# A vision tower's linear attention: the gate projected with channels on the partitions

**Profile.** One profiled execution on the slowest core, in us unless ns is written; L12 is line 12 of the kernel. 1 busy time (PEld: TensorE's weight loads), 2 busy tenths in 40 slices (PEclk: granted clock), 3 DMA queues, 4 the chain that ended last, 5 costly groups with the idle time before them and its releaser, 6 DMA issues.

```text
span 8522.9 us, 196620 instructions
## 1 busy us (share of the span) xinstructions
PE 7813.3 (92%) x64514; PEld 6704.7 (79%) x64514; DVE 5979.0 (70%) x17885; ACT 3952.8 (46%) x10882; POOL 4105.5 (48%) x8964
## 2 busy tenths in 40 slices
PE   6999999999999999999999999999999999999998
PEld 5777877778777787877787778777777777787777
DVE  5777667676777776767767777677676776776765
ACT  3444444444444444444444444444444444444443
POOL 3454544444444544545444445444454544444543
PEclk8999989999999999999999999999999999999998
DMA  1111111011111110111111101111111111111110
GB/s 44 20 15 20 17 18 20 15 20 17 19 19 18 19 20 15 20 17 18 20 17 18 20 15 20 17 18 20 15 20 20 15 21 17 18 20 16 20 17 12
DMA packets 948121, 159.32 MB, mean 19 GB/s; under 512 B 918869, under 2 KB 931958, under 8 KB 946776
## 3 DMA queue, kind: packets, MB, share of 16 engines
q1 hardware_dynamic: 947160, 146.25, 10.4%
HBM read 82.57 MB, written 63.62 MB: 17 GB/s over the span
## 4 chain that ended last, share of the span: by engine, by line
PE 69%; DVE 18%; issue 7%; DMA 4%; ACT 2%; DVEq 0%; POOL 0%; SPq 0%; ACTq 0%; POOLq 0%
PE bank L509 27%; PE bank L426 7%; PE bank L609 5%; PE bank L435 5%; PE bank L479 5%; PE bank L393 4%; DVE yc L1264 2%; DVE l_ L1318 2%; PE bank L543 2%; DMA inverses<-inv 2%; PE bank L492 2%; DMA xc<-inverses 2%; PE bank L499 2%; ACT xn L851 1%; DVE y L1340 1%
## 5 line engine op out<-in xcount | busy, mean ns | idle before, releaser
L1040 POOL TENSOR_TENSOR l<-l_,mask 98x392 f32<-98x392 f32 x512 | 485.4, 948 | 1750.5 <-DVE l_ L1318 1750.5
L509 PE MATMUL bank<-xn,lt 128*98 128x98 f32 x8192 | 936.4, 259 | 220.0 <-issue 182.7
L1264 DVE SCALAR_TENSOR_TENSOR yc<-bank,conv_w,yc 128x193 f32<-128x193 f32 (+2 forms) x3072 | 1089.2, 409 | 23.6 <-ACT yc L785 23.6
L509 PEld LDWEIGHTS bank<-xn,lt 128*98 128x98 f32 x8192 | 885.3, 175 | 253.7 <-issue 190.8
L1340 DVE TENSOR_TENSOR y<-bank,mask 98x392 f32<-98x392 f32 x1024 | 575.3, 562 | 584.9 <-PE bank L509 584.4
L1057 POOL TENSOR_TENSOR inv_tmp<-lanes,inv 63x12 f32<-63x12 f32 (+5 forms) x3072 | 868.2, 283 | 220.7
L1060 POOL TENSOR_TENSOR inv<-inv,inv_tmp 63x12 f32<-63x12 f32 (+5 forms) x3072 | 813.2, 265 | 240.8
L426 PE MATMUL bank<-hT,w_qkv 128*128 128x196 f32 x4096 | 872.5, 361 | 0.0
L785 ACT ACTIVATE yc<-bank,conv_w 128x196 f32<-128x196 f32 x1024 | 377.9, 420 | 932.3 <-PE bank L426 930.8
L867 ACT ACTIVATE w_<-bank,small_c 98x256 f32<-98x256 f32 x512 | 242.5, 474 | 1169.5 <-PE bank L509 1169.5
L426 PEld LDWEIGHTS bank<-hT,w_qkv 128*128 128x128 f32 x4096 | 749.6, 210 | 0.0
(11 more groups left out here) (172 smaller groups left out, 18638.4 us busy)
## 6 DMA issues: line engine op xcount, KB each, us to landing
xT<-in_x SPq DMA_DIRECT2D x64, 588.0 KB, 3.8
inverses<-inv SPq DMA_DIRECT2D x256, 96.5 KB
xc<-inverses SPq DMA_DIRECT2D x256, 96.5 KB
out<-out_t SPq DMA_DIRECT2D x64, 196.0 KB
h_kept<-h SPq DMA_DIRECT2D x64, 196.0 KB
blocks<-lc SPq DMA_DIRECT2D x256, 48.2 KB
lanes<-blocks SPq DMA_DIRECT2D x256, 48.2 KB
w_qkv<-in_w_qkv SPq DMA_DIRECT2D x1, 2048.0 KB
```

The costliest lines, as they stand in the source:

```text
L509: mm = pe.matmul(into[0:C, h_ * w:(h_ + 1) * w], lhsT(h_), rhs(h_), start=True, stop=True)
L1040: nc.gpsimd.tensor_tensor(l14[:, c], l_[:], over(mask[:, LOWER, :], QH, 1), ALU.mult).then_inc(sem["l14_ready"], 1)
L1264: V.scalar_tensor_tensor(yc[:, tile, late:], bank[4 + half][:, r * T:(r + 1) * T - late], w, yc[:, tile, late:], ALU.mult, ALU.add).then_i ...
```

**Starting point.**

| what | value |
|---|---|
| median time of 3 runs | 8497.95 us (8480.84 to 8499.97) |
| the profiled execution | 8524.7 us, span 8522.9 us |
| TensorE matmuls (PE) busy | 7813.3 us, 92% |
| weight loads (PEld) busy | 6704.7 us, 79% |
| VectorE (DVE) busy | 5979.0 us, 70% |
| ScalarE (ACT) busy | 3952.8 us, 46% |
| GpSimd (POOL) busy | 4105.5 us, 48% |
| mean granted TensorE clock | 0.942 of full |
| chain that ended last | PE 69%, DVE 18%, issue 7%, DMA 4%, ACT 2% |

**Reference program.**

```python
mixed_qkv = hidden_states @ W_qkv
z = (hidden_states @ W_z).reshape(b_, t_, HV, DV)
...
mixed_qkv = _causal_conv_silu(mixed_qkv, conv_w)
...
var = jnp.mean(o * o, axis=-1, keepdims=True)
o = o * jax.lax.rsqrt(var + EPS) * norm_w * jax.nn.silu(z)
return o.reshape(b_, t_, V_DIM) @ W_out
```

**Patch.** The gate's projection puts 128 channels on the partitions and the 196 tokens in the columns, with w_z as the loaded weights. The tiles zt and zs take that layout. GpSimd's product zc is gone: gated multiplies the output by the norm's scale alone, and the gate is multiplied in after the transpose, as VectorE reads the transposed output from PSUM. ScalarE's read_ogT is gone; VectorE's stands behind the second convolution in slots 0 and 1, and behind to_state in slots 2 and 3. TensorE's order isn't changed.

```diff
@@ -186,7 +186,7 @@
         th = sb("th", [128, CT, T])
         vb = sb("vb", [128, 2, T])
         sq = sb("sq", [128, 2, T])
-        zt = sb("zt", [C, NC, QH * DH])
+        zt = sb("zt", [128, 2, T])
         ss = sb("ss", [C, NC, QH])
         sse = sb("sse", [C, NC, QH])
         rn = sb("rn", [C, NC, QH])
...
@@ -199,7 +199,7 @@
         l14 = sb("l14", [C, NC, QH, C])
         lc = sb("lc", [C, NAX, BK])
         qk = sb("qk", [128, NP, 2, T])
-        zs = sb("zs", [C, NP, NC, QH, DH])
+        zs = sb("zs", [128, NP, 2, T])
         rqh = sb("rqh", [C, NP, NC, QH])
         rq2 = sb("rq2", [C, NP, NC, QH])
         gam = sb("gam", [C, NP, 2, NC, QH])
...
@@ -228,8 +228,7 @@
         o = sb("o", [C, NC, QH, DH])
         osq = sb("osq", [C, NC, QH, DH])
         oss = sb("oss", [C, 4, NC, QH])
-        zc = sb("zc", [C, NC, QH, DH])
-        ogT = sb("ogT", [128, NP, 2, NC, C])
+        ogT = sb("ogT", [128, NP, 2, T])
 
         upto, above, eye = (mask[:, k, :] for k in (UPTO, ABOVE, EYE))
         below, halves = small_c[0:C, 0:1], small_c[:, 1:3]
...
@@ -430,10 +429,10 @@
             def project_z(b, p, c):
                 if c == 0 and not is_first(b, p):
                     pe.wait_ge(sem["rv_ready"], before(b, p, "rv_ready", 2))
-                if True:
-                    for k in range(KD):
-                        mm = pe.matmul(bank[6][0:C, c * QH * DH:(c + 1) * QH * DH], hT[:, k, c * C:(c + 1) * C],
-                                       w_z[:, k, p * QH * DH:(p + 1) * QH * DH], start=(k == 0), stop=(k == KD - 1))
+                tile = 2 * p + c
+                for k in range(KD):
+                    mm = pe.matmul(bank[6][:, c * T:(c + 1) * T], w_z[:, k, tile * 128:(tile + 1) * 128],
+                                   hT[:, k, :], start=(k == 0), stop=(k == KD - 1))
                 if c == NC - 1:
                     mm.then_inc(sem["z_psum"], 1)
 
...
@@ -807,7 +806,7 @@
                 if not is_first(b, p):
                     act.wait_ge(sem["zs_ready"], before(b, p, "zs_ready", 1))
                 act.wait_ge(sem["z_psum"], value(b, "z_psum", p + 1))
-                nc.scalar.activation(zt[:], bank[6][0:C, :].rearrange("p (c n) -> p c n", c=NC), ACT.Tanh, scale=0.5
+                nc.scalar.activation(zt[:], bank[6][:, 0:2 * T].rearrange("p (r n) -> p r n", r=2), ACT.Tanh, scale=0.5
                                      ).then_inc(sem["ztanh_ready"], 1)
 
             def read_sums(b, p):
...
@@ -881,13 +880,6 @@
                 act.wait_ge(sem["o0_ready"], value(b, "o0_ready", p + 1))
                 act.wait_ge(sem["o1_ready"], value(b, "o1_ready", p + 1))
                 nc.scalar.activation(osq[:], o[:], ACT.Square).then_inc(sem["osq_ready"], 1)
-
-            def read_ogT(b, p):
-                act.wait_ge(sem["ogT_psum"], value(b, "ogT_psum", p + 1))
-                nc.scalar.activation(ogT[:, p],
-                                     bank[7][:, 0:2 * NC * C].rearrange("p (r c n) -> p r c n", r=2, c=NC), ACT.Copy
-                                     ).then_inc(sem["ogT_ready"], 1)
-
 
             def read_turned(b, dst, psum, ready):
                 act.wait_ge(sem[psum], value(b, psum))
...
@@ -949,18 +941,12 @@
                     tanh_conv(*a, 0)
                     tanh_z(*a)
                     square_qk(*a)
-                if is_head:
-                    read_ogT(b, p - 1)
-                if is_tail:
-                    read_ogT(b - 1, NP - 1)
                 read_u1(b, p, 0)
                 if a:
                     read_sums(*a)
                 read_w(b, p, 0)
                 if a:
                     read_k(*a)
-                if p and not is_head:
-                    read_ogT(b, p - 1)
                 if a:
                     decays(*a, 0)
                 if a:
...
@@ -1078,8 +1063,6 @@
             def scale_gate(b, p):
                 pool.wait_ge(sem["orn_ready"], value(b, "orn_ready", p + 1))
                 nc.gpsimd.tensor_tensor(oss[:, 0], oss[:, 3], rqh[:, p], ALU.mult).then_inc(sem["oc_ready"], 1)
-                pool.wait_ge(sem["oc_ready"], value(b, "oc_ready", p + 1))
-                nc.gpsimd.tensor_tensor(zc[:], zs[:, p], over(oss[:, 0], DH, 3), ALU.mult).then_inc(sem["zc_ready"], 1)
 
             def front_alone(b, p):
                 norms(b, p)
...
@@ -1276,8 +1259,8 @@
             def silu_z(b, p):
 
                 dve.wait_ge(sem["ztanh_ready"], value(b, "ztanh_ready", p + 1))
-                V.scalar_tensor_tensor(zs[:, p].rearrange("p c h d -> p c (h d)"), zt[:], 1.0,
-                                       bank[6][0:C, :].rearrange("p (c n) -> p c n", c=NC), ALU.add, ALU.mult
+                V.scalar_tensor_tensor(zs[:, p], zt[:], 1.0, bank[6][:, 0:2 * T].rearrange("p (r n) -> p r n", r=2),
+                                       ALU.add, ALU.mult
                                        ).then_inc(sem["zs_ready"], 1)
 
             def scales(b, p):
...
@@ -1385,8 +1368,13 @@
                 V.tensor_tensor(oss[:, 1], oss[:, 0], rq2[:, p], ALU.mult).then_inc(sem["oms_ready"], 1)
 
             def gated(b, p):
-                dve.wait_ge(sem["zc_ready"], value(b, "zc_ready", p + 1))
-                V.tensor_tensor(o[:], o[:], zc[:], ALU.mult).then_inc(sem["og_ready"], 1)
+                dve.wait_ge(sem["oc_ready"], value(b, "oc_ready", p + 1))
+                V.tensor_tensor(o[:], o[:], over(oss[:, 0], DH, 3), ALU.mult).then_inc(sem["og_ready"], 1)
+
+            def read_ogT(b, p):
+                dve.wait_ge(sem["ogT_psum"], value(b, "ogT_psum", p + 1))
+                V.tensor_tensor(ogT[:, p], bank[7][:, 0:2 * T].rearrange("p (r n) -> p r n", r=2), zs[:, p], ALU.mult
+                                ).then_inc(sem["ogT_ready"], 1)
 
             def front_alone(b, p):
                 convolve(b, p, 0)
...
@@ -1465,13 +1453,17 @@
                     silu_z(*a)
                     convolve(*a, 1)
                 if is_head:
+                    read_ogT(b, p - 1)
                     embedding(b + 1)
                 if is_tail:
+                    read_ogT(b - 1, NP - 1)
                     residual(b - 1)
                     layer_stats(b - 1, h1, "2")
                     move_h(b)
                 solved(b, p, 0)
                 to_state(b, p)
+                if p and not is_head:
+                    read_ogT(b, p - 1)
                 if a:
                     scales(*a)
                     decayed(*a, 0)
...
@@ -1507,6 +1499,7 @@
                 b = NI - 1
                 mean_squares(b, NP - 1)
                 gated(b, NP - 1)
+                read_ogT(b, NP - 1)
                 residual(b)
                 layer_stats(b, h1, "2")
                 layer_scale(b, h1, xf, "2")
```

More of the change, by code:

```diff
@@ L63 @@
     o_psum=2 * NP, o0_ready=NP, o1_ready=NP, osq_ready=NP, oss_ready=NP, oms_ready=NP, oeps_ready=NP, orn_ready=NP,
-    oc_ready=NP, zc_ready=NP, og_ready=NP, ogT_psum=NP, ogT_ready=NP,
+    oc_ready=NP, og_ready=NP, ogT_psum=NP, ogT_ready=NP,
     attn_psum=1, h1_ready=1, h_moved=1, stats2_ready=2, var2_ready=2, vare2_ready=1, rstd2_ready=1, normed2=2,
@@ L608, in attention_out @@
                     for q in range(VT):
-                        mm = pe.matmul(bank[7][0:C, c * D:(c + 1) * D], ogT[:, q // 2, q % 2, c, :], w_out[:, q, :],
+                        mm = pe.matmul(bank[7][0:C, c * D:(c + 1) * D], ogT[:, q // 2, q % 2, c * C:(c + 1) * C], w_out[:, q, :],
                                        start=(q == 0), stop=(q == VT - 1))
@@ L995, in epilogue @@
                 b = NI - 1
-                read_ogT(b, NP - 1)
                 read_turned(b, xfT, "xfT_psum", "xfT_ready")
```

**Outcome.** New time over old: 1.0221, so slower.

| | before | after |
|---|---|---|
| median time | 8491.96 us (4 runs) | 8680.38 us (4 runs, 8663.0 to 8690.43) |
| ratio | 1 | 1.0221, 95% interval 1.0197 to 1.0245 |
| span of the profiled execution | 8522.9 us | 8688.6 us |
| TensorE matmuls busy | 7813.3 us | 7790.3 us |
| VectorE / ScalarE / GpSimd busy | 5979.0 / 3952.8 / 4105.5 us | 6061.0 / 3834.9 / 3813.5 us |

A forecast was written before the change was run, and what follows sets the result against it. TensorE was taken to set the pace: 6.0 us lost in pairs 0 and 1 less 1.1 gained in pairs 2 and 3, 4.9 us an image, about 300 us over 63 images, gave 8790 us after a little off for overlap; range 8600 to 8860.

The forecast's parts named there:

- The main cause: Pairs 0 and 1: VectorE's read stands behind the v convolution, TensorE wants it before attention_out or embed; 3.0 us lost each.
- The gate's saving: TensorE's gate projection, each pair: eight records of 196 columns cost 1.52 instead of 2.06 us, 0.54 us less.
- The wait: TensorE before attention_out or embed, pairs 0 and 1: waits 1.8 us for the read, net +1.3 us, twice an image.
- The clock's loss: Behind the new wait, pairs 0 and 1: TensorE's clock falls, losing about 1.7 us more; without it about 8590 us.
- The gain in slots 2 and 3: Pairs 2 and 3: VectorE reads where its next inputs aren't ready anyway, gain kept: 2 x 0.55 = 1.1 us an image.
- Sum: Per image: pairs 0 and 1 lose 2 x 3.0 = 6.0 us, less 1.1 gained: 4.9 us, over 63 images about 300 us.
- the convolution's start: VectorE's convolution of v starts about 0.6 us earlier, behind the shorter gate and a gate product of 392 elements, not 512.
- The relief of GpSimd and ScalarE: Work taken from GpSimd and ScalarE: claimed to be off the path; no size given.

**Why the prediction was right in direction and mechanism, and too high.**

The kernel took 8680 us where 8790 (8600 to 8860) was forecast: slower as forecast, by 2.2%.

An image takes four slots, one for each pair of heads. attention_out, the output projection, stands in slot 0 and embed, the next image's embedding, in slot 1. A slow stretch is one in which TensorE's granted clock was at its lower level, 0.50 of full. Times of a slot come from one profiled execution of each kernel.

- **The main cause** was named: VectorE, which works its list in order, reads the turned output behind the second convolution, and TensorE needs it earlier for attention_out and embed. That is shown. With the read alone moved ahead of the convolution the kernel took 8378.9 us instead of 8680.4; with only the read moved to VectorE in the old kernel it took 8829.5 us against 8500.2. The Trainium skill, "TensorE: Matmul & The Clock Gate", section "Architectural detail: the array is 16× 32×32, not 1× 128×128", says that VectorE's and ScalarE's queues are strictly first in, first out; the trace agrees: the output was turned at 4013.46 us and read at 4016.07, behind 0.56 us of gate product and 2.05 us of convolution.
- **The gate's saving was oversized.** The forecast took 0.54 us a pair from a run of eight records of 196 columns in a row (1.52 us) against two groups of four of 256 (1.03 us each). The gate is issued in two groups, and a group of four of 196 takes 0.85 us: 2 x 0.18 = 0.36 us. The busy sums say the same, 89.7 us over 256 pairs, 0.35 us. With the wait gone, undisturbed slots 0 and 1 were 0.34 and 0.33 us shorter than before the change.
- **The wait** was forecast at 1.8 us and was 1.6 (203.2 us in 127 waits). It is shorter mainly because TensorE, with less saved in the gate, came later; the net loss, from the old start of attention_out to the end of the read, doesn't depend on that. Net 1.3 us was forecast in slots 0 and 1, and 1.39 and 1.47 us were found where the clock stayed up. In the slot 0 read in detail the convolution ended 0.47 us sooner than before, and not 0.6 as forecast, which accounts for about 0.1 us of the difference.
- **The clock's loss was oversized.** The step "in attention_out, all TensorE work, that loses about 1.7 us more", taken for both slots, assumed a fall at each wait. It came in 18 of 64 attention_outs and 46 of 64 embeds: 0.6 and 1.5 us in the mean, 2.1 us an image and not 3.4. Each slowed one lost more than forecast, about 2.1 us (38.7 us over 18, 96.5 us over 46). Why embed was hit more often than attention_out is open. That the wait causes it is shown: with matmuls put into it embed fell from 6.94 to 5.45 us, attention_out from 7.75 to 7.19, and the kernel from 8680.4 to 8609.1 us. The Trainium skill's same page, "A second HAM failure mode: psum-queue depth-cycling", tells, of a bf16 kernel, that TensorE idled briefly between groups of matmuls and its clock went back and forth between its two levels; the trace agrees in float32, with waits of 1.6 us and 64 of the 128 attention_outs and embeds slowed behind them.
- **The gain in slots 2 and 3 was undersized**: 1.1 us forecast, 0.85 + 1.39 = 2.2 us measured. In undisturbed slots 2 it was 0.48 us, near the 0.55 forecast, but partly by luck: the gate gives 0.35 of it, and where the other 0.13 us comes from no run separates. No slot 3 before or after was undisturbed. The rest of the gain includes shorter slow stretches, whose size changed from kernel to kernel (slot 2 took 26.46, 26.91 and 27.16 us in the mean in three kernels that are the same there) and which no single edit was tied to.
- **Sum.** Forecast: 6.0 - 1.1 = 4.9 us an image. Measured: slot 0 +1.96, slot 1 +2.97, slots 2 and 3 -2.24, together 2.7 us. The errors in the clock and in slots 2 and 3 both made the forecast too high; that in the convolution's start made slots 0 and 1 too low by 0.1 to 0.2 us each. How much of the 2.24 us would come again in another execution isn't shown.
- **The relief of GpSimd and ScalarE** was called off the path. GpSimd lost 292 us of work and ScalarE 118. For ScalarE's copy the forecast is borne out: with ScalarE doing the copy as before and the gate's product left out, the kernel was no faster (8374.2 us) than with VectorE's read in a good place (8378.9 us), and no slower. GpSimd's relief was not tested by itself.

**What to carry to other kernels.**

When work moves to another engine, ask less how long it takes there than what stands ahead of it in that engine's list, and who waits behind it: the same 0.56 us read cost 301 us in one place and nothing 2.4 us earlier. Count a TensorE wait twice, once as a wait and once for the clock that may fall with it: here 203.2 us of waits came with 135.2 us of slower matmuls. Take a matmul's duration from a group issued in the same number: here eight records in a row took 1.52 us, and two groups of four take 2 x 0.85 = 1.70 us.

**What was not expected of the hardware.**

TensorE doing more was faster: four useless matmuls in a 1.6 us wait, 1008 more matmul records in the trace (65522 against 64514), took 71 us off. With slots 0 and 1 cured, the unedited slots 2 and 3 lost 0.97 us an image; whether the slow stretches moved there because of the edit is open. One slow stretch in the changed kernel lasted from 4117.65 to 4144.96 without a break, most of a slot 3 that ran from 4111.75 to 4149.87. In 22 us of it TensorE was busy for 19.88 (window, length, busy us of PE, PEld, DVE, ACT and POOL, clock, DMA share, GB/s; the changed kernel):

```profile
4118.00:4140.00 22.00, 19.88 (x110) 16.34 (x110) 10.66 (x34) 7.32 (x19) 5.18 (x8) 0.50 0.10 14
```

Why the clock stayed low there is open; no run tried it.
